# Attention values in column tiles of TensorE instead of row tiles, with the sums in tiles of their own

## The edit

Column tiles for values, sums apart.

A group of 128 keys has PT of two steps, the two query halves (`half`), and in each 512 columns for the two scores matmuls (`odd`). Before, its values were two units of two pairs of matmuls: each matmul took 64 rows of keys, V and ones side by side as 128 columns of weights, and 512 columns of PT. Now a group is one unit every second step: four matmuls over all 128 rows of keys with the 64 columns of V as weights, in column tile 0 or 64 of the array by query half, and four matmuls with 32 columns of ones as weights, in column tiles 0, 32, 64 and 96, into a PSUM tensor of their own (psU). The columns of Wq and bq are ordered by parity on the host, so that the two query halves are the even and the odd queries, and each half of psO holds what belongs to its half of A2. At the end of a part VectorE copies psO and psU, swaps neighbouring quarters of the sums, adds them, inverts them in four instructions instead of eight, and multiplies once instead of twice. The plan of the fill work allows one slot instead of two in odd steps. The wait of the values between the halves of the array is gone.

```diff
-RECS = 8
+RECS = 4
+NORMS = RECS + 3
...
 def value_units(s):
 
-
     out = []
     for p in ((s - 3) // STEPS - 1, (s - 3) // STEPS):
         r = s - STEPS * p
-        if not (0 <= p < NB * NP and 5 <= r <= STEPS + 2):
+        if not 0 <= p < NB * NP:
             continue
-        if r < 7:
-            out += [(p, 0, r - 5), (p, 1, r - 5)]
-        else:
-            g, second = (r - 3) // 2, (r - 3) % 2
-            out.append((p, g, (g + 1 + second) % 2))
+        if r in (5, 6):
+            out.append((p, r - 5))
+        elif 7 <= r <= STEPS + 1 and r % 2 == 1:
+            out.append((p, (r - 3) // 2))
     return out
 
 
 def value_count(p, g):
 
-    return 2 * (32 * p + g) + 2 + (g == 0)
+    return 32 * p + g + 1
 
 
 def is_switch(group, k):
@@ -94,7 +93,7 @@
             at[G] = []
             while len(at[G]) < n:
                 r = s % STEPS
-                top = 0 if r in (5, 6) else 3 if r in (3, 4) else 2
+                top = 0 if r in (5, 6) else 3 if r in (3, 4) else 1 if r % 2 else 2
...
-    V = alloc("V", [128, 8192], BF16)
+    V = alloc("V", [128, 4096], BF16)
+    ones = alloc("ones", [128, 32], BF16)
...
-    o_sb = alloc("o_sb", [128, 1024], F32)
-    rec = alloc("rec", [64, 1024], F32)
+    o_sb = alloc("o_sb", [128, 512], F32)
+    u_sb = alloc("u_sb", [128, 512], F32)
+    t_sb = alloc("t_sb", [128, 512], F32)
+    rec = alloc("rec", [128, 512], F32)
...
-        psO = E(nc.psum_tensor("psO", [128, 1024], F32))
+        psO = E(nc.psum_tensor("psO", [128, 512], F32))
+        psU = E(nc.psum_tensor("psU", [128, 512], F32))
...
-                for j in (2 * m, 2 * m + 1):
-                    e.dma_start(AP(V, j * 1024, [[8192, 128], [128, 8], [1, 64]]),
-                                AP(vsh, h * 524288 + j * 64, [[4096, 128], [512, 8], [1, 64]])).then_inc(sV[m], 16)
+                e.dma_start(AP(V, m * 128, [[4096, 128], [512, 8], [1, 128]]),
+                            AP(vsh, h * 524288 + m * 128, [[4096, 128], [512, 8], [1, 128]])).then_inc(sV[m], 16)
...
-            side_now, done_units = [0], [0]
-
-            def values(p, g, side):
-
+            def values(p, g):
 
                 h, m, fb = p // NP, g // 8, g % 8
-                if g == 0 and side == 0:
-                    if p >= 1:
-                        e.wait_ge(vO, p)
+                if g == 0 and p == 0:
+                    e.wait_ge(vInit, 2)
+                if g == 0 and p >= 1:
+                    e.wait_ge(vO, p)
                 if p % NP == 0 and h >= 1 and fb == 0:
-                    e.wait_ge(sV[m], 32 * h)
+                    e.wait_ge(sV[m], 16 * h)
                 if p == NB * NP - 1 and g >= 30:
                     e.wait_ge(aExp, STEPS * p + 2 * g + 2)
-                if side != side_now[0]:
-                    e.wait_ge(pV, done_units[0])
-                    side_now[0] = side
-
-                def one(half, odd, upper):
-                    lo = 64 * upper
-                    v = ((2 * m + odd) * 8 + fb) * 128
+
+                def weights(half, odd):
                     at = ((2 * g + half) % PTR) * 1024 + odd * 512
-                    return e.matmul(psO[:, half * 512:half * 512 + 512],
-                                    V[lo:lo + 64, v:v + 128], PT[lo:lo + 64, at:at + 512], start=(g == 0 and side == 0 and odd == 0),
-                                    stop=(g == 31 and side == 1 and odd == 1), tile_position=(lo, 0))
+                    return PT[:, at:at + 512]
 
                 for odd in range(2):
-                    one(0, odd, side)
-                    last = one(1, odd, 1 - side)
+                    v = fb * 512 + (2 * m + odd) * 64
+                    for half in range(2):
+                        e.matmul(psO[64 * half:64 * half + 64, :], V[:, v:v + 64], weights(half, odd),
+                                 start=(g == 0 and odd == 0), stop=(g == 31 and odd == 1),
+                                 tile_position=(0, 64 * half))
+                for half in range(2):
+                    for odd in range(2):
+                        at = 64 * half + 32 * odd
+                        last = e.matmul(psU[at:at + 32, :], ones[:, :], weights(half, odd),
+                                        start=(g == 0), stop=(g == 31), tile_position=(0, at))
                 last.then_inc(pV, 1)
-                done_units[0] += 1
...
-                for p, g, side in value_units(s):
-                    values(p, g, side)
+                for p, g in value_units(s):
+                    values(p, g)
...
             def take_sums(p):
 
-                e.wait_ge(pV, STEPS * (p + 1))
+                e.wait_ge(pV, value_count(p, 31))
                 if p >= 1:
-                    e.wait_ge(vMul, 2 * p)
-                e.tensor_copy(o_sb[:, 0:512], psO[:, 0:512])
-                e.tensor_copy(o_sb[:, 512:1024], psO[:, 512:1024]).then_inc(vO, 1)
+                    e.wait_ge(vMul, p)
+                e.tensor_copy(o_sb[:, :], psO[:, :])
+                e.tensor_copy(u_sb[:, :], psU[:, :]).then_inc(vO, 1)
+
+            def swap_quarters(p):
+
+                e.wait_ge(vO, p + 1)
+                for q in range(4):
+                    a, b = 32 * q, 32 * (q ^ 1)
+                    e.tensor_copy(t_sb[a:a + 32, :], u_sb[b:b + 32, :]).then_inc(vSwap, 1)
+
+            def add_quarters(p):
+
+                e.wait_ge(vSwap, 4 * (p + 1))
+                e.tensor_tensor(u_sb[:, :], u_sb[:, :], t_sb[:, :], ALU.add).then_inc(vSum, 1)
 
             def invert(p, k):
 
+                e.wait_ge(vSum, p + 1)
+                c = k * (512 // RECS)
+                e.reciprocal(rec[:, c:c + 512 // RECS], u_sb[:, c:c + 512 // RECS]).then_inc(vRec, 1)
+
+            def divide(p):
+
+                e.wait_ge(vRec, RECS * (p + 1))
+                e.tensor_tensor(AP(A2, (p % NP) * 64, [[4096, 128], [512, 8], [1, 64]]),
+                                o_sb[:, :], rec[:, :], ALU.mult).then_inc(vMul, 1)
+
+            def normalize_queries(p, k):
                 if k == 0:
-                    e.wait_ge(vO, p + 1)
-                c = k * (1024 // RECS)
-                e.reciprocal(rec[:, c:c + 1024 // RECS], o_sb[64:128, c:c + 1024 // RECS]).then_inc(vRec, 1)
-
-            def divide(p, par):
-
-                if par == 0:
-                    e.wait_ge(vRec, RECS * (p + 1))
-                e.tensor_tensor(AP(A2, par * 64 * 4096 + (p % NP) * 64, [[4096, 64], [512, 8], [1, 64]]),
-                                AP(o_sb, par, [[1024, 64], [2, 8], [16, 64]]),
-                                AP(rec, par, [[1024, 64], [2, 8], [16, 64]]), ALU.mult).then_inc(vMul, 1)
-
-            def normalize_queries(p, k):
-                if k < RECS:
-                    invert(p, k)
+                    swap_quarters(p)
+                elif k == 1:
+                    add_quarters(p)
+                elif k < RECS + 2:
+                    invert(p, k - 2)
                 else:
-                    divide(p, k - RECS)
+                    divide(p)
...
-            for k in range(RECS + 2):
+            for k in range(NORMS):
                 normalize_queries(p, k)
...
+    def parted(w):
+
+        return f32(w).reshape(-1, 64, 8, 2).transpose(0, 3, 2, 1).reshape(-1, 1024)
...
-        Wq=rows(L0_attn_Wq), Wk=rows(L0_attn_Wk), Wv=rows(L0_attn_Wv), Wo=rows(L0_attn_Wo),
-        bq=f32(L0_attn_bq), bk=f32(L0_attn_bk), bo=f32(L0_attn_bo), b2=f32(L0_ffn_b2),
+        Wq=rows(parted(L0_attn_Wq)), Wk=rows(L0_attn_Wk), Wv=rows(L0_attn_Wv), Wo=rows(L0_attn_Wo),
+        bq=f32(parted(L0_attn_bq).reshape(1024)), bk=f32(L0_attn_bk), bo=f32(L0_attn_bo), b2=f32(L0_ffn_b2),
```

More of the change, by code:

```diff
@@ L162 @@
 NORM, PREP = side_plan()
-NORMED = {p: s for s, (p, k) in NORM.items() if k == RECS + 1}
+NORMED = {p: s for s, (p, k) in NORM.items() if k == NORMS - 1}
 assert all(NORMED[NP * h - 1] < HSTEPS * h + O_AT for h in range(1, NB))
@@ L302, in build_nc @@
         vInit, vEv, vO, vRec, vMul = sem("vInit"), sem("vEv"), sem("vO"), sem("vRec"), sem("vMul")
+        vSwap, vSum = sem("vSwap"), sem("vSum")
         vPrep, vGacc, vX1bf, vLn1, vY = sem("vPrep"), sem("vGacc"), sem("vX1bf"), sem("vLn1"), sem("vY")
@@ L608, in group_inputs @@
                         e.wait_ge(sW["o"], 16)
-                    e.wait_ge(vMul, 2 * (NP * h + 2 * i + 2))
+                    e.wait_ge(vMul, NP * h + 2 * i + 2)
                 if kind == "f1":
@@ L779, in _ @@
             e.memset(warm[0:1, 0:8], 0.0).then_inc(vInit, 1)
-            e.memset(AP(V, 64, [[8192, 128], [128, 64], [1, 64]]), 1.0)
+            e.memset(ones[:, :], 1.0).then_inc(vInit, 1)
             def evacuate(G):
@@ L790, in evacuate @@
                         if n is None:
-                            dst = (K[:, at:at + 512] if kind == "k" else
-                                   AP(V, (2 * i + tile) * 128, [[8192, 128], [1024, 8], [1, 64]]))
+                            dst = K[:, at:at + 512] if kind == "k" else V[:, at:at + 512]
                         else:
```

## The program it belongs to

```python
Q = (x @ Wq + bq) * scale
K = (x @ Wk + bk) * scale
V = x @ Wv + bv
Qr = transpose(Q.reshape(B * H, dk, L), (0, 2, 1))   # L = 1024 queries, dk = 64, per head
Kr = K.reshape(B * H, dk, L)
w = softmax(matmul(Qr, Kr))                          # L x L, per head
Vr = transpose(V.reshape(B * H, dv, L), (0, 2, 1))
a = matmul(w, Vr).reshape(B, L, D)
x = layernorm(x + a @ Wo + bo)
h = relu(x @ quantize(W1).T + b1)
x = layernorm(x + h @ quantize(W2).T + b2)
```

## Where the time went without the edit

| what | value |
|---|---|
| time, median of 2 (lowest, highest) | 2284.21 us (2281.88, 2286.55) |
| the profiled execution: time, span of its slowest core | 2278.68 us, 2277.1 us |
| spans of the eight cores | 2254.7 to 2277.1 us |
| busy: TensorE, ScalarE, VectorE, GpSimd | 2140.1, 1945.4, 820.5, 118.8 us |
| first exponential starts; values matmuls start | 71.68 us; 76.3 to 2114.1 us |
| chain that ended last, by engine | PE 64%, ACT 19%, DMA 6%, issue 6%, DVE 4% |
| VectorE: reciprocals of the sums | 256 of 903 ns, 215.5 us |

### One profiled run, no edit

The page is one execution under the profiler, slowest core; times in us unless marked ns, Lnnn a source line. Parts: engine busy times, 40 slices in busy tenths (PEclk is TensorE's granted clock), DMA queues, the critical chain, the costliest instruction groups (busy, mean ns, idle before and its releaser), DMA issues.

```text
span 2277.1 us, 48866 instructions; the slowest of 8 cores (2254.7 to 2277.1 us)
## 1 busy us (share of the span) xinstructions
PE 2140.1 (94%) x17712; PEld 1071.4 (47%) x17712; DVE 820.5 (36%) x1018; ACT 1945.4 (85%) x2050; POOL 118.8 (5%) x125
## 2 busy tenths in 40 slices
PE   4999999999898999999999999999999999999598
PEld 1456455545344544555444555455345544544243
DVE  1343344545566564221232222121252221122532
ACT  0688999989898999999999999999999999999100
POOL 0000010000011000000110000010120000010300
PEclk9888999999999999999999999999999999999899
DMA  9644384525867553234401111243311112342247
GB/s 166 163 112 116 90 181 122 128 64 145 195 167 194 164 161 123 89 96 128 126 15 38 50 45 56 94 127 111 84 25 43 52 38 71 98 126 93 65 156 251
DMA packets 117444, 248.68 MB, mean 109 GB/s; under 512 B 51424, under 2 KB 51680, under 8 KB 116192
## 3 DMA queue, kind: packets, MB, share of 16 engines
q1 hardware_dynamic: 113760, 224.59, 35.0%
q0 software_dynamic: 3456, 20.97, 4.6%
HBM read 218.26 MB, written 35.65 MB: 112 GB/s over the span
## 4 chain that ended last, share of the span: by engine, by line
PE 64%; ACT 19%; DMA 6%; issue 6%; DVE 4%; SPq 1%; ACTq 0%; POOL 0%; DVEq 0%; POOLq 0%
PE psO L732 27%; ACT PT L765 19%; PE psF L638 16%; PE psS L706 10%; PE psS L708 5%; PE psS L683 4%; DMA Wv_sb<-Wv 2%; DMA wq<-qout 2%; PE psF L683 2%; DMA gscr<-gacc 1%; DMA grow<-gscr 1%; DVE x L806 1%; SPq L470 0%; ACTq L764 0%; DVE stats L827 0%
## 5 line engine op out<-in xcount | busy, mean ns | idle before, releaser
L765 ACT ACTIVATE PT<-psS 128x1024 bf16<-128x1024 f32 x2048 | 1943.9, 1035 | 166.3 <-PE psS L708 145.3
L732 PE MATMUL psO<-PT,V 64*128 64x512 bf16 x8192 | 1337.5, 381 | 10.8 <-DVE o_sb L896 9.2
L706 PE MATMUL psS<-Q,K 64*128 64x512 bf16 x2048 | 777.3, 380 | 39.1 <-ACT PT L765 17.2
L708 PE MATMUL psS<-Q,K 64*128 64x512 bf16 x2048 | 785.7, 384 | 0.0
L732 PEld LDWEIGHTS psO<-PT,V 64*128 64x128 bf16 x8192 | 505.8, 94 | 383.3 <-issue 135.6
L706 PEld LDWEIGHTS psS<-Q,K 64*128 64x128 bf16 x2048 | 191.7, 94 | 446.7 <-issue 399.2
L638 PE MATMUL psF<-x1T,ring 64*128 64x512 bf16 x1536 | 303.0, 377 | 6.1 <-DVE hT L809 5.3
L638 PE MATMUL psF<-ring,hT 64*128 64x512 bf16 x1536 | 277.6, 376 | 1.0 <-DVE hT L809 1.0
L903 DVE RECIPROCAL rec<-o_sb 64x128 f32<-64x128 f32 x256 | 215.5, 903 | 4.5
L708 PEld LDWEIGHTS psS<-Q,K 64*128 64x128 bf16 x2048 | 191.8, 94 | 42.7 <-issue 1.7
L809 DVE TENSOR_SCALAR hT<-psF,b1c 128x512 bf16<-128x512 f32 x106 | 74.7, 747 | 337.4 <-PE psF L638 327.2
(11 more groups left out here) (69 smaller groups left out, 807.5 us busy)
## 6 DMA issues: line engine op xcount, KB each, us to landing
ring<-wq SPq DMA_DIRECT2D x192, 512.0 KB, 3.4
Wch<-W SPq DMA_DIRECT2D x128, 512.0 KB, 6.0
wq<-qout SPq DMA_DIRECT2D x64, 256.0 KB, 5.5
Q<-qs SPq DMA_DIRECT2D x64, 128.0 KB, 4.3
x<-x POOLq DMA_DIRECT2D x16, 512.0 KB, 10.6
y<-x SPq DMA_DIRECT2D x16, 512.0 KB, 3.6
xT<-xT POOLq DMA_DIRECT2D x4, 1024.0 KB, 34.7
qs<-stg SPq DMA_DIRECT2D x32, 128.0 KB, 3.1
```

The costliest lines, as they stand in the source:

```text
L706: e.matmul(psS[:, at:at + 512], K[0:64, g * 128:g * 128 + 128], Q[0:64, q:q + 512], start=True, stop=True, tile_position=(0, 0))
L708: e.matmul(psS[:, at + 512:at + 1024], K[64:128, g * 128:g * 128 + 128], Q[64:128, q:q + 512], start=True, stop=True, tile_position=(64, 0 ...
L732: return e.matmul(psO[:, half * 512:half * 512 + 512], V[lo:lo + 64, v:v + 128], PT[lo:lo + 64, at:at + 512], start=(g == 0 and side == 0 ...
L765: e.activation(PT[:, (s % PTR) * 1024:(s % PTR) * 1024 + 1024], psS[:, (s % 2) * 1024:(s % 2) * 1024 + 1024], AF.Exp, scale=SOFT_SCALE).th ...
```

## On the chip

Change in run time: +5.0%.

| | before | after |
|---|---|---|
| median time, measured beside each other | 2279.17 us | 2396.61 us |
| ratio, 95% interval | | 1.0498 (1.0461 to 1.0535) |
| span of the profiled execution's slowest core | 2277.1 us | 2379.0 us |
| busy TensorE, ScalarE, VectorE | 2140.1, 1945.4, 820.5 us | 2233.8, 1969.3, 748.8 us |
| ScalarE idle ahead of exponentials | 166.3 us | 247.2 us |

The medians take in executions in which the cores of a die ran slower at a lower granted clock, while the ratio leaves these out: 5.0% of 2279 us is 113 us.

The account below looks back on a forecast made before the run. Attention, shared by TensorE and ScalarE, was taken to bound the kernel: two steps fall from 1.99 to 1.90 us, 0.09 less times 1,024, about 90 us off 2284, giving 2195 us, range 2120 to 2380.

Parts of the forecast that it names:

- 8.3 passes in two steps before and 7.3 after: TensorE in two attention steps: 2 scores, 2.3 fill and 4 values pairs, 1.77 us; the change makes it 7.3, 1.56 us.
- price for a change of tiling: End of attention before: first full-array matmul starts 0.31 us after the last values matmul instead of 0.21, a 0.10 us gap.
- three gaps: Three changes of the array's tiling per two attention steps, 0.10 us each, bringing TensorE from 1.56 to 1.86 us.
- TensorE's bare need after: Two attention steps after the change: 7.3 passes, 1.56 us, plus three gaps of 0.10 us make 1.86 us.
- ScalarE's 1.83: Exponentials in attention set the pace without fill work, 1.83 us per two steps; as floor, about 2120 us.
- term for stalls: Two attention steps: 1.90 us expected with stalls, against 1.86 without, above all at each part's start.
- TensorE's bare need before: Two attention steps before the change: 8.3 pairs of half-array matmuls at about 0.21 us, 1.77 us, little room for late starts.
- the mean of the fill work: Attention's fill work counted as 2.3 pairs per two steps, from 2,352 slots over 1,024 step pairs.
- the gathering only at the start of a part: Stalls expected above all at each part's start, where three groups of values follow one another; within the 1.90 us.
- VectorE is off the path: VectorE's part shrinks, with half the reciprocal work, but does not bound the kernel.
- The strongest way to a slower kernel: Each tiling change drains the array, exposing weight loads for 0.25 us: 2.31 us per two steps, about 2600; slower overall 0.28.

## Review

### Why the prediction was wrong

The change was forecast to take about 90 us off; it added 113 us, 5.0%. The main cause is that in two steps of attention it saves one pass of TensorE (matmuls side by side over 512 columns, 0.21 us) and pays for it with three changes of the array's tiling, 0.34 us together, on the engine that sets the pace where two steps hold three slots of fill work, three pairs of steps in five after the change (a slot is one pass of projection or feed-forward matmuls, put between scores and values). Taking one of the three changes away, with values and sums in tiles of one shape, brought 79 of the 113 us back (ratio 1.015 instead of 1.050). Four changes added to the kernel before, by putting its values on the full array with as many passes in the same steps and a wait less, cost 292 us. A second, smaller cause is that the values now all lie in every second step: the values of the kernel before gathered in this way, with no change of tiling and the fill work planned as after, cost 2.5%, 55 us. The two costs do not simply add up, since a gap that falls into time in which TensorE waits costs nothing, so no exact split of the 113 us is given.

Step by step:

- The forecast counted 8.3 passes in two steps before and 7.3 after, and that was right. Column tiles run side by side as row tiles do: four matmuls of 32 columns span 0.40 us, one alone 0.39, and four of 64 columns take two passes, 0.62 us. The Trainium skill, page TensorEngine Tiling (Array Packing), section Key Properties, says that tiles operate independently; the trace agrees.
- Its price for a change of tiling was nearly right: 0.10 us, read from one change at the end of attention before; the trace after has 0.10, 0.12 and 0.13. So the forecast already held three gaps, 0.30 us together, against one pass of 0.21. The Trainium skill, page TensorEngine Tiling (Array Packing), section Key Properties, also says that a change of tiling mode, not of the tile alone, drains the engine. The trace agrees as far as it goes: these gaps stand at the changes of mode, and where only the tile changes, passes follow one another at 0.22 to 0.24 us unless TensorE waits for another engine. Whether the array is empty in the gaps no row shows. At nearly every change in the trace after, the first load of the new tiling starts 1 to 5 ns ahead of its first matmul; the loads of the second values pass, within a tiling, start 0.21 us ahead of theirs.
- The step that failed is the comparison. The forecast set TensorE's bare need after, 1.86 us in two steps, near ScalarE's 1.83, added 0.04 us for stalls, and subtracted the 1.90 from the 1.99 us that two steps *took* before. That term for stalls was mis-sized: TensorE's bare need before was 1.77 us, and 0.22 us had come on top of it. Some of it lay in the fifth and sixth of the 64 steps of a part, which took 2.41 us together, and still 2.38 after. Some lay in pairs with four slots of fill work, 2.57 us on average; the new plan allows three at most, but it makes pairs with three slots commoner, 61% after against 38%. So the surplus stayed. Need against need, its own figures said 1.86 - 1.77 = 0.09 us *more*, 92 us, about 2375 us; the measured median is 2397. With the true gaps the need after is 1.56 + 0.34 = 1.90 us and the measured mean of two steps 2.10: 0.20 us on top, nearly as before, where the forecast had 0.04.
- It took the mean of the fill work, 2.3 slots in two steps, for what each pair of steps has. But pairs with three slots took 1.94 us before and 2.07 after, both near TensorE's need, while pairs with none took ScalarE's 1.83 before and about 1.92 on average after. What the full pairs lose is given back in the emptier ones only in small part: the medians of pairs with one or two slots were 1.77 to 1.87 us in both kernels. That ScalarE cannot catch up because scores have only two buffers is a reading that no run tested.
- It saw the gathering only at the start of a part, where three groups of values follow one another. The first ten steps of a part did grow, from 10.54 to 11.02 us, but that is some 15 us in 32 parts; the steps behind them lost the rest. There most odd steps became about 1.41 us long and the even ones mostly 0.56 to 0.66. Even with no fill work two steps took about 1.83 and 2.00 us in turns instead of 1.83, but only with the changes of tiling in the long step: gathered alone, they took 1.84.
- That VectorE is off the path was right: its busy time fell from 820.5 to 748.8 us, and nothing came of it.
- The strongest way to a slower kernel was named (dear changes of tiling), but at 0.25 us each, a price that no row of the runs shows, for 2600 us in all. It did not need so much, for some 0.11 us each was enough.

### What to carry to other kernels

Compare like with like: an engine's counted need after goes against its counted need before, and the measured surplus over that need is carried over unless the change removes what causes it. Here that gave 2375 us where 2397 were measured. Count the changes of TensorE's tiling in the order in which instructions are issued; here each cost half a pass of 512 columns, so where TensorE sets the pace, a better packing that brings more than two changes for every pass that it saves is a loss, and the first repair is to give neighbouring matmuls tiles of one shape. Here that repair alone left the kernel 1.5% above the one before, with two changes still paid for one pass and the values still gathered. When two engines share the limit, even steps count too: the same passes gathered in every second step cost 2.5%.

### What the runs showed of the hardware

The gap was much the same, 0.10 to 0.13 us, for the changes read here: from tiles of 64 rows and 128 columns to 128x64, to 128x32 and to the full 128x128 array, back from each of them, and from 128x64 to 128x32. Between tiles of one shape passes followed one another at 0.22 to 0.24 us, also when eight values matmuls with weights of 32 columns each and four sums matmuls followed one another: twelve matmuls and their loads in three passes, 0.44 us from the first of the values to the sums and 0.32, with the gap, from there to the scores.
